# Causal score blocks moved behind the gated stage, and expert ranking counted by two strided sums

### What is the reference?

```python
h = tok(x)                                   # silu and sigmoid features, projected to 64 channels
h = h + gated(layernorm(h))                  # scores q k^T, relu, square, times v, gate u, project
h = h + ffn_block(layernorm(h))              # causal attention, then 8 experts

# gated(x): all 4096 keys for all 4096 queries
uv = silu(xn @ W_uv + b_uv); u, v, base = split(uv)
attn = square(relu((base * gamma0 + beta0) @ (base * gamma1 + beta1).T / sqrt(128)))
out = (u * (attn @ v)) @ W_o + b_o

# ffn_block(x): causal attention in sequences of 4096, 4 heads of 16, 2 key heads
att = softmax(where(causal, rope(q) @ rope(k).T / 4, -1e30))
x = x + (att @ v) @ wo.T
probs = softmax(rmsnorm(x) @ router.T)       # 8 experts
tp, ti = top_k(probs, 2); weights = tp / (sum(tp) + 1e-9), zero elsewhere
out = x + sum_e weights[e] * (silu(f @ w1[e].T) * (f @ w3[e].T)) @ w2[e].T
```

### What does the change do?

All attend and weigh_causal steps go behind the gated stage; the late probability banks are used from the first bank on, so every block runs with a lag of 2 units and value products three units at a time. The rows of the last chunk come at step 13 of its chain and no longer at step 8. The comparisons of the experts are laid out so that one strided sum over a row of `no_less` gives "ahead" and one gives "behind"; the limit is written into that buffer once, by GpSimd. In the expert stage the ranking takes three slots and not four, and the weights are turned at hidden block 7 and not 9.

```diff
+COMPARED = NE * (NE - 1) + 2 * NE
+def clear_comparisons(eng, chain, b):
+    chain.then(eng.memset(b["no_less"][:], 0.0))
+    chain.ready()
+    chain.then(eng.tensor_copy(b["no_less"][:, :, 0:NE], bcast(b["limit"][:], 1, CT)))
+    chain.ready()
 def compare_experts(dve, chain, b):
...
     for gap in range(1, NE):
-        chain.then(dve.tensor_tensor(no_less[:, gap - 1, :, 0:NE - gap], prob[:, :, 0:NE - gap], prob[:, :, gap:NE], ALU.is_ge))
-    for count in (b["ahead"], b["behind"]):
-        chain.then(dve.memset(count[:], 0.0))
+        first = gap * (NE + 1)
+        chain.then(dve.tensor_tensor(no_less[:, :, first:first + NE - gap], prob[:, :, 0:NE - gap], prob[:, :, gap:NE], ALU.is_ge))
     chain.ready()
-def count_experts(dve, chain, b, gaps):
-    for gap in gaps:
-        for count, part_of in ((b["ahead"], slice(gap, NE)), (b["behind"], slice(0, NE - gap))):
-            chain.then(dve.tensor_tensor(count[:, :, part_of], count[:, :, part_of], b["no_less"][:, gap - 1, :, 0:NE - gap], ALU.add))
-        chain.ready()
 def pick_experts(dve, chain, b, ranked):
-    chain.then(dve.tensor_tensor(ahead[:], ahead[:], b["behind"][:], ALU.subtract))
+    earlier = no_less[:, :, NE:NE * NE].rearrange("p t (g e) -> p t e g", e=NE)
+    later = no_less[:, :, 0:NE * (NE + 1)].rearrange("p t (g e) -> p t e g", e=NE + 1)[:, :, 0:NE, :]
+    chain.then(dve.tensor_reduce(ahead[:], earlier, AX.X, ALU.add))
+    chain.then(dve.tensor_reduce(behind[:], later, AX.X, ALU.add))
     chain.ready()
-    chain.then(dve.tensor_tensor(ahead[:], ahead[:], bcast(b["limit"][:], 1, CT), ALU.is_lt))
+    chain.then(dve.tensor_tensor(ahead[:], ahead[:], behind[:], ALU.subtract))
     chain.ready()
-    chain.then(dve.tensor_tensor(prob[:], prob[:], ahead[:], ALU.mult))
+    chain.then(dve.scalar_tensor_tensor(out=prob[:], in0=ahead[:], scalar=0.0, in1=prob[:], op0=ALU.is_lt, op1=ALU.mult))
...
-IN_GATED = 2
+ROUTED_IN = 2
-LAG, TOGETHER = (1, 2), (2, 3)
+LAG, TOGETHER = 2, 3
+ALL_BANKS = PROB_BANKS + LATE_BANKS
...
     raws = [step for j in range(OWN - 1) for step in raw_steps(j)]
-    units = [(k, step) for k in range(IN_GATED) for step in block_steps(k)]
...
-        if units and not 6 <= t % PAIRS < 8 and t > shifted.get(BLOCKS[units[0][0]][-1], ALL_PAIRS) and \
-                free >= sum(step[0] in TURNED for step in units[0][1]):
-            jobs[t] += units.pop(0)[1]
...
-    chain = [[summed, add_y], [stats], [split, ("experts_in",)], [], [], [], [], [], [rows], [], [projected],
+    chain = [[summed, add_y], [stats], [split, ("experts_in",)], [], [], [], [], [], [], [], [], [], [], [rows], [], [projected],
              [("last_rope", last)], [], [], [], [], [keys], [queries]]
-    blocks = {k: block_steps(k) for k in range(IN_GATED, len(BLOCKS))}
+    blocks = {k: block_steps(k) for k in range(len(BLOCKS))}
...
-    units += [(k, step) for k in range(IN_GATED, final) for step in blocks[k]]
+    units = [(k, step) for k in range(final) for step in blocks[k]]
...
             def exponential(k, n, i):
...
-                if e - first >= banks_in_turn:
-                    act.wait_ge(weighed, weighed_unit(*ATTENDS[e - banks_in_turn][0:2]))
-                elif k >= IN_GATED:
-                    act.wait_ge(weighed, weighed_unit(IN_GATED - 1, len(units_of(IN_GATED - 1)) - 1))
+                if e >= ALL_BANKS:
+                    act.wait_ge(weighed, weighed_unit(*ATTENDS[e - ALL_BANKS][0:2]))
+                elif e >= PROB_BANKS:
                     wait_ready(act, ("summed", CHUNKS - 1))
...
                 elif kind == "late_parts":
                     parts.make_late(pool, chain, weights, ident)
+                    clear_comparisons(pool, chain, b)
                     pool.sem_inc(parts_made, 1)
...
             def rank(n):
                 dve.wait_ge(exp_made, n + 1)
+                dve.wait_ge(parts_made, 1)
                 compare_experts(dve, chain, b)
-                count_experts(dve, chain, b, range(1, NE))
                 pick_experts(dve, chain, b, ranked)
...
-ROWS_AT, ROUTE_AT, RANK_AT, WEIGHTS_AT = 2, 3, (4, 5, 6, 7), 9
+ROWS_AT, ROUTE_AT, RANK_AT, WEIGHTS_AT = 2, 3, (4, 5, 6), 7
...
                 elif g == RANK_AT[2]:
-                    count_experts(dve, chain, b, range(1, NE))
-                elif g == RANK_AT[3]:
                     pick_experts(dve, chain, b, ranked)
```

More of the change, by code:

```diff
@@ L440, in compare_experts @@
     for gap in range(1, NE):
-        chain.then(dve.tensor_tensor(no_less[:, gap - 1, :, 0:NE - gap], prob[:, :, 0:NE - gap], prob[:, :, gap:NE], ALU.is_ge))
-    for count in (b["ahead"], b["behind"]):
-        chain.then(dve.memset(count[:], 0.0))
+        first = gap * (NE + 1)
+        chain.then(dve.tensor_tensor(no_less[:, :, first:first + NE - gap], prob[:, :, 0:NE - gap], prob[:, :, gap:NE], ALU.is_ge))
     chain.ready()
-def count_experts(dve, chain, b, gaps):
-    for gap in gaps:
-        for count, part_of in ((b["ahead"], slice(gap, NE)), (b["behind"], slice(0, NE - gap))):
-            chain.then(dve.tensor_tensor(count[:, :, part_of], count[:, :, part_of], b["no_less"][:, gap - 1, :, 0:NE - gap], ALU.add))
-        chain.ready()
-def pick_experts(dve, chain, b, ranked):
-    prob, ahead, top = b["prob"], b["ahead"], b["top"]
-    chain.then(dve.tensor_tensor(ahead[:], ahead[:], b["behind"][:], ALU.subtract))
+def pick_experts(dve, chain, b, ranked):
+    prob, ahead, behind, top, no_less = (b[name] for name in ("prob", "ahead", "behind", "top", "no_less"))
+    earlier = no_less[:, :, NE:NE * NE].rearrange("p t (g e) -> p t e g", e=NE)
+    later = no_less[:, :, 0:NE * (NE + 1)].rearrange("p t (g e) -> p t e g", e=NE + 1)[:, :, 0:NE, :]
+    chain.then(dve.tensor_reduce(ahead[:], earlier, AX.X, ALU.add))
+    chain.then(dve.tensor_reduce(behind[:], later, AX.X, ALU.add))
     chain.ready()
-    chain.then(dve.tensor_tensor(ahead[:], ahead[:], bcast(b["limit"][:], 1, CT), ALU.is_lt))
+    chain.then(dve.tensor_tensor(ahead[:], ahead[:], behind[:], ALU.subtract))
     chain.ready()
-    chain.then(dve.tensor_tensor(prob[:], prob[:], ahead[:], ALU.mult))
+    chain.then(dve.scalar_tensor_tensor(out=prob[:], in0=ahead[:], scalar=0.0, in1=prob[:], op0=ALU.is_lt, op1=ALU.mult))
     chain.ready()
@@ L549, in block_steps @@
 def block_steps(k):
-    U, lag, batch = len(units_of(k)), LAG[k >= IN_GATED], TOGETHER[k >= IN_GATED]
+    U = len(units_of(k))
     steps, first = [], 0
-    for u in range(U + lag):
+    for u in range(U + LAG):
         step = [("attend", k, u, i) for i in range(banks_of(k, u))] if u < U else []
-        end = u - lag + 1
-        if end == U or end > first and end % batch == 0:
+        end = u - LAG + 1
+        if end == U or end > first and end % TOGETHER == 0:
             step += [("weigh_causal", k, n) for n in range(first, end)]
@@ L611, in attention_plan @@
     raws = [step for j in range(OWN - 1) for step in raw_steps(j)]
-    units = [(k, step) for k in range(IN_GATED) for step in block_steps(k)]
-    shifted = {}
     for t in range(ALL_PAIRS):
@@ L624, in attention_plan @@
             jobs[t].append(raws.pop(0))
-            shifted[j] = t + PEAK_PAIRS
-            jobs[shifted[j]].append(raws.pop(0))
-        if units and not 6 <= t % PAIRS < 8 and t > shifted.get(BLOCKS[units[0][0]][-1], ALL_PAIRS) and \
-                free >= sum(step[0] in TURNED for step in units[0][1]):
-            jobs[t] += units.pop(0)[1]
+            jobs[t + PEAK_PAIRS].append(raws.pop(0))
     plan = opening
@@ L649, in attention_plan @@
     summed, add_y, stats, split, rows, projected, rope, keys, queries = (step for _, step in key_steps(last))
-    chain = [[summed, add_y], [stats], [split, ("experts_in",)], [], [], [], [], [], [rows], [], [projected],
+    chain = [[summed, add_y], [stats], [split, ("experts_in",)], [], [], [], [], [], [], [], [], [], [], [rows], [], [projected],
              [("last_rope", last)], [], [], [], [], [keys], [queries]]
-    blocks = {k: block_steps(k) for k in range(IN_GATED, len(BLOCKS))}
+    blocks = {k: block_steps(k) for k in range(len(BLOCKS))}
     for at, step in ((9, ("square", 0)), (10, ("sums", 0)), (11, ("flat_inverse", 0)), (12, ("split", 2 * CHUNKS)),
                      (18, ("rows", 2 * CHUNKS)), (19, ("route", 0)), (21, ("margin", 0)), (22, ("exponentials", 0))):
-        blocks[IN_GATED][at].append(step)
+        blocks[ROUTED_IN][at].append(step)
     for i in range(2 * EXPERT_PIECES):
@@ L711, in __init__ @@
         self.routed = [nc.dram_tensor(f"routed{n}", (NE, CH), F32, kind="Internal").ap() for n in range(HALVES)]
-        self.b = {"prob": m.sb("prob", [P, CT, NE]), "no_less": m.sb("no_less", [P, NE - 1, CT, NE]),
+        self.b = {"prob": m.sb("prob", [P, CT, NE]), "no_less": m.sb("no_less", [P, CT, COMPARED]),
                   "ahead": m.sb("ahead", [P, CT, NE]), "behind": m.sb("behind", [P, CT, NE]),
@@ L887, in prob_bank @@
         def prob_bank(k, n, i):
[L889 to L892, removed]
```

(12 more changed lines are left out.)

### What did one profiled run look like?

The page is one execution under the profiler, slowest core; times in us unless marked ns, Lnnn a source line. Parts: engine busy times, 40 slices in busy tenths (PEclk is TensorE's granted clock), DMA queues, the critical chain, the costliest instruction groups (busy, mean ns, idle before and its releaser), DMA issues. The chain is left out here.

```text
span 654.9 us, 10108 instructions; the slowest of 8 cores (646.8 to 654.9 us)
## 1 busy us (share of the span) xinstructions
PE 595.4 (91%) x3490; PEld 419.5 (64%) x3490; DVE 465.3 (71%) x760; ACT 439.9 (67%) x558; POOL 304.4 (46%) x536
## 2 busy tenths in 40 slices
PE   3588999999999999989999999999999889978777
PEld 0256777888877777756677776667665444555543
DVE  1757879866867687677568978776887586860855
ACT  4554776677777777787667677777665566777522
POOL 0246657765545743850742285064334408070545
PEclk9866999999999999999999999999999989999899
DMA  8100001000000000000000000000004000024033
GB/s 161 35 1 2 2 0 22 2 0 1 1 1 2 1 1 1 1 1 0 2 2 1 0 2 0 2 2 1 0 2 122 2 1 2 2 48 127 1 98 91
DMA packets 9234, 12.03 MB, mean 18 GB/s; under 512 B 4458, under 2 KB 5290, under 8 KB 9162
## 3 DMA queue, kind: packets, MB, share of 16 engines
q1 hardware_dynamic: 8176, 10.78, 7.0%
q0 software_dynamic: 784, 0.34, 0.4%
q10 hardware_dynamic: 224, 0.26, 0.2%
HBM read 11.42 MB, written 0.29 MB: 18 GB/s over the span
## 5 line engine op out<-in xcount | busy, mean ns | idle before, releaser
L1242 ACT ACTIVATE ga.attn<-at.banks 128x1024 f32<-128x1024 f32 x128 | 131.4, 1026 | 118.3 <-PE at.banks L975 100.7
L1539 DVE TENSOR_TENSOR over.attn_lo<-ga.attn,ga.attn_hi 128x1024 fp32r<-128x1024 f32 x128 | 164.1, 1282 | 4.1
L1567 DVE TENSOR_REDUCE at.peaks<-at.banks 128x1 f32<-128x512 f32 x144 | 95.2, 686 | 68.3 <-PE at.banks L1038 49.4
L1244 ACT ACTIVATE ga.attn<-ga.attn 128x1024 f32<-128x1024 f32 x128 | 135.8, 1061 | 4.1
L973 PE MATMUL at.banks<-ga.qhi,ga.khi 128*128 128x512 f32 x256 | 112.3, 439 | 0.9 <-DVE ga.klo L1525 0.7
L987 PE MATMUL at.banks<-ga.attn_hi,ga.Vhi 128*128 128x512 f32 x256 | 109.5, 428 | 0.0
L975 PE MATMUL at.banks<-ga.qhi,ga.klo 128*128 128x512 f32 x256 | 102.9, 402 | 0.0
L974 PE MATMUL at.banks<-ga.qlo,ga.khi 128*128 128x512 f32 x256 | 102.8, 401 | 0.0
L1535 DVE CAST ga.attn_hi<-ga.attn 128x1024 fp32r<-128x1024 f32 x128 | 97.9, 765 | 6.3 <-ACT ga.attn L1244 6.0
L988 PE MATMUL at.banks<-ga.attn_hi,ga.Vlo 128*128 128x512 f32 x256 | 101.1, 395 | 0.0
L991 PE MATMUL at.banks<-over.attn_lo,ga.Vhi 128*128 128x512 f32 x256 | 79.4, 391 | 0.0
(11 more groups left out here) (268 smaller groups left out, 891.3 us busy)
## 6 DMA issues: line engine op xcount, KB each, us to landing
over.spread<-routed SPq DMA_DIRECT2D x12, 160.0 KB, 4.2
tok.x<-x SPq DMA_DIRECT2D x7, 256.0 KB, 8.7
over.spread<-routed SPq DMA_DIRECT2D x6, 256.0 KB, 5.2
over.spread<-routed SPq DMA_DIRECT2D x4, 224.0 KB
over.w1raw<-w SPq DMA_DIRECT2D x2, 340.0 KB, 4.7
over.w3raw<-w SPq DMA_DIRECT2D x2, 340.0 KB, 6.6
over.spread<-routed SPq DMA_DIRECT2D x10, 64.0 KB
over.down<-w SPq DMA_DIRECT2D x1, 576.0 KB, 7.7
```

The costliest lines, as they stand in the source:

```text
L1242: act.activation(attn[:, i % SLOTS, :], both, ACT.Relu).then_inc(relu_made, 1)
L1244: act.activation(attn[:, i % SLOTS, :], attn[:, i % SLOTS, :], ACT.Square).then_inc(squared, 1)
L1539: dve.tensor_tensor(attn_lo[:, i % SLOTS, :], attn[:, i % SLOTS, :], attn_hi[:, i % SLOTS, :].bitcast(F32), ALU.subtract).then_inc(lo_made, 1)
L1567: dve.tensor_reduce(peaks[:, h, c:c + 1], bank(step), AX.X, ALU.max).then_inc(taken_by_dve, 1)
```

### What were the times without the change?

| | us |
|---|---|
| median of 3 runs | 656.16 (651.82 to 657.08) |
| profiled execution: time / span of its slowest core | 656.7 / 654.9 |
| PE busy / DVE / ACT / POOL | 595.4 / 465.3 / 439.9 / 304.4 |
| PE busy, 140 to 210 and 280 to 350 us (of 70 each) | 70.0, 67.4 |
| PE busy, 500 to 520, 520 to 540, 540 to 560, 560 to 580, 580 to 600, 600 to 620 us (of 20 each) | 17.7, 17.6, 18.6, 19.1, 17.1, 13.2 |
| granted clock, 500 to 520, 520 to 540, 600 to 620 us | 1.00, 0.91, 0.83 |
| last score product of the gated stage's chunk 7 done, about | 505 |
| last causal exponential, about | 602 |

### What was expected?

TensorE was taken to bound the gated stage, with the stage behind it shared and TensorE short of filled time there. The move's net -4 and the ranking's -2.5 gave 656.2 - 4 - 2.5 = 649.7 us, range 644 to 656.

### Faster or slower?

The kernel now needs 3.1% less time.

The changed kernel takes 634.07 us, median of 4 runs (633.02 to 634.88), against 654.59 us for the kernel before beside it: ratio 0.9687, 95% interval 0.9639 to 0.9734. That is 20.5 us, where 6.5 us were forecast.

The account below looks back on a forecast made before the run.

Parts of the forecast that it names:

- a gated stage 21 us shorter: Gated stage: moving blocks 0 and 1 out takes away 16 us of TensorE work and 5 us of waits.
- a late stage (from there to the experts) 17 us longer: Behind the gated stage: thirty more banks cost 16 us, settling of blocks 2 us, added filler gives back 1 us.
- a ranking that gives 2.5 us in the expert stage: Second half's ranking, on the path to the end: weights turned some 4 us earlier, of which 2.5 us is gained.
- The waits that the forecast listed: Gated stage: TensorE waits for banks held by exponentials or maxima and delayed gates, 7.5 us shown, perhaps 5 gone.
- the filler: Late stage: added filler for the last chunk's chain of rows, rope and keys gives back about 1 us.
- The price of 0.53 us a bank: Late stage: three banks with products take TensorE 1.55 us; ScalarE's exponentials 0.53 us each; thirty more are 16 us.
- the first half's is off the path: First half's ranking: claimed to be off the path, so no gain was counted for it.
- The other side: Late stage bound by ScalarE and hand-overs, 30 banks 26 us, no waits given back: about 661 us; slower 0.09.

### Why the forecast of the size was wrong: the late stage was priced as if it were full

The forecast was 6.5 us, in three terms: a gated stage 21 us shorter, a late stage (from there to the experts) 17 us longer, a ranking that gives 2.5 us in the expert stage. 20.5 us came, ratio 0.9687 (0.9639 to 0.9734). The main cause of the outcome: 26 score banks with 14 value products, together with their waits, cost the gated stage 22.7 us, and with the turn of the last chunk's rows set five steps later they made the late stage only 5.9 us longer (with the old ranking; 4.3 us with the new one). They could, because TensorE stood idle for 14.0 of that stage's 102.4 us before and for 9.0 of 108.3 us with them in it.

1. *"The gated stage loses 16 us of TensorE work and 5 us of waits."* It held: 387.2 to 364.5 us between the first and the last gate product (VectorE's, one for each of the eight chunks), mean of eight cores, 22.7 us. TensorE was busy 376.6 us of it before and 360.9 us after, so 15.7 us is work and 7.1 us idle time. The waits that the forecast listed summed to 7.5 us, and it took 5 of them; nearly all went. One count in it was wrong: 26 banks ran there and not 30. The nine loads of ScalarE's function table, 1.28 us each, that stood between the first and the last gate product went too; what they cost the stage by themselves was not told apart.

2. *"Thirty more banks behind it are 16 us, settling 2 us, and the filler gives back 1 us."* This is the step that failed: +17 us were forecast and +5.9 us came. Four of the thirty banks, 2.1 us at its own price, were never there. The price of 0.53 us a bank was read at the end of the late stage, where TensorE and ScalarE are both full; three banks took 1.55 us there before and after. It was then applied to the whole stage. But of the 97.3 us from 505.4 to 602.7 us TensorE was busy 87.65, and 529.0 to 533.1 us ran at a granted clock of 0.60; after the change it was busy 97.86 of 100.7 us at 1.00. The forecast itself said that TensorE is short of filled time during the last chunk's chain, and still put what that gives back at 1 us.

   With block 1 alone moved (14 banks, 6 value products) and block 0 left in the gated stage the late stage grew by 0.4 us, from 102.4 to 102.8: TensorE was busy 4.6 us longer in it and idle 4.2 us less. With all 26 banks and the old ranking it was busy 10.9 us longer and idle 5.0 us less. So the work came cheaper than the 18 us of the forecast as well, and cheaper than the 15.7 us by which the gated stage was relieved. Of these last 4.8 us about 1 us, by estimate, is low clock that went (mean granted clock of the stage 0.98 before, 0.99 with them); the rest is open. A longer lag between banks and value products plays a small part at most: with the old lag for these two blocks the kernel took 634.95 us against 634.07, with overlapping intervals.

3. *The later turn of the last chunk's rows was treated as filler worth 1 us.* On top of the move it was worth 8.3 us. The move alone, rows left where they were, took 645.4 us (ratio 0.9859, 0.9838 to 0.9881), with a late stage 13.9 us longer than before. That 26 banks at 0.53 us make 13.8 us is chance: 7.4 of the 13.9 us were a wait and a low clock. With the rows five steps later the kernel took 637.1 us and the late stage was 5.9 us longer. The two terms cannot be priced apart, and that is a second thing the sum had wrong. The rows need GpSimd's chain, which is done 13.4 to 13.6 us after the last gate product in every kernel here. Moving block 0 out of the gated stage made the first eight steps behind it short of work, so TensorE reached the rows early, waited 4.00 us and then ran 7.2 us at a mean granted clock of 0.53. By the rows the clock is at 1.2 GHz after the stop (granted 0.50 from 494.5 to 500.3 us; six score products from 497.70 to 500.26 us, 0.43 us each) and at 2.4 GHz later (granted 1.00 from 500.6 us; 0.22 us for the score product at 519.67 us). The Trainium skill, in "TensorE: Matmul & The Clock Gate", Part 1, "What's actually happening", says that the gate knows only these two rates and that idleness throttles it; by that, the trace agrees, the 0.53 being a mean over both. The Trainium skill, in "TensorE: Matmul & The Clock Gate", Part 3, "The mechanism", says that matmuls start and end in program order; this trace agrees in that the banks standing behind the rows did not run during the 4.00 us.

   The later turn has no value of its own. In the kernel before it gives 3.2 us (652.2 us, ratio 0.9951), with block 1 alone moved it costs 2.9 us by the ratios (0.9850 to 0.9894) and 4.1 us by the late stage, with both blocks moved it gives 8.3 us. One reading is near at hand: TensorE should reach the dependent turn when the other engine is done, not sooner and not much later. The first half is shown by the wait of 4.00 us; the second is argued. With block 1 alone moved the rows came 5.4 us after the pair was ready, and cost; in the kernel before they came 3.7 us after it, and the kernel gained all the same.

4. *"The ranking gives 2.5 us, in the expert stage; the first half's is off the path."* The size was near, the place was not. With the old ranking put back the kernel took 637.1 us, 3.0 us more, and 1.7 us of that lie in the late stage, where TensorE had waited 1.75 us for the first half's weights in the kernel before, 1.57 us with the old ranking put back, and not at all in the changed kernel. TensorE takes that turn in its own order, so 7.2 us of small VectorE operations (575.0 to 582.2 us) could stop it; they are 5.0 us now (556.8 to 561.8 us). The expert stage did get 2.5 us shorter (47.8 to 45.3 us), but that it matches is luck: with the old ranking it was already 46.5 us, so the ranking gave 1.2 us of it. The rest came with the move, and no run says why.

5. *The other side* (a late stage bound by ScalarE, 0.85 us a bank, no waits given back, 661 us) did not come: ScalarE was busy 81.2 of 100.7 us there, and TensorE 97.9. Its sum does not come out either: 656.2 - 16 + 26 - 2.5 is 663.7 us.

What stays open: in which way the moved banks fill the empty time (fewer raw scores for each bank, so that maxima hold TensorE less, or more banks ready while the rope runs) was not told apart, nor whether another step of the rows would give more, as only two were run; up to 2 us may be the lag.

The Trainium skill advises, in "Perfetto Trace Analysis", "Optimization Strategy", that a kernel with several regimes may gain by interleaving them. Here the interleaving that was undone had put work into the regime that was already full (TensorE busy 376.6 of 387.2 us), and the one that paid was that of block banks with the last chunk's chain.

### What carries over to other kernels?

Price moved work by the stretch that it goes into, not by the rate of its fullest part: first look how long the engine stands idle or at a low clock there, since moved work can fill that time. Whether it does depends on the order: the same 26 banks made the late stage 13.9 us longer with the rows at one step and 5.9 us longer with the rows at another. Work taken out of a full stretch takes its waits with it, here 7 us on top of 15.7. After each such move look again at every instruction that waits for another engine and count what stands ahead of it in the stream: five steps gave 8 us here, and in a neighbouring variant the same five steps cost 3. And count the instructions that do the work by themselves: table loads and the like carry the same line number.

### What did the runs show of the hardware?

With blocks 0 and 1 moved and the rows left where they were, one wait of TensorE of 4.00 us cost it by estimate 3.4 us more afterwards, as 7.2 us at a mean granted clock of 0.53. In the kernel before a wait of 1.8 us, about 11 us after another of 1.3 us, was followed by 4.1 us at 0.60. In the changed kernel two strided sums over 128x224 and 128x256 elements took VectorE 0.55 and 0.59 us, where the fourteen additions that they replace filled 576.5 to 580.1 us in the kernel before, one of them lasting 1.13 us for four elements a partition. Each load of ScalarE's function table took 1.28 us.
